# Two-stage start of the first feed-forward stage, and state-space terms in nine pieces

## The edit

Start: the weights of chunk 0 are loaded after the first two token tiles rather than after four; GpSimd splits their gate part and their up part apart, each with a semaphore of its own, and the first product waits for the gate part alone. VectorE computes the statistics of token tiles 2 and 3 after it has normalised tiles 0 and 1 rather than before, and splits the transposed tiles 0 and 1 before the variance of 2 and 3. Between: the state-space terms ahead of the Cauchy matmuls are nine pieces, one after each of the chunks 0 to 8. End of the half: the Cauchy matmuls stand behind the last chunk's product and write another bank, and roots and phases stand behind the second layer norm.

```diff
--- before.py
+++ after.py
@@ -217,6 +217,8 @@
     bias_loaded = sem("bias_loaded")
     gu_hi_done = sem("gu_hi_done")
     gu_ready = sem("gu_ready")
+    gate_hi_done = sem("gate_hi_done")
+    gate_ready = sem("gate_ready")
     gu_used = sem("gu_used")
     wait_passed = sem("wait_passed")
     silu_done = sem("silu_done")
@@ -291,10 +293,13 @@
             sp.wait_ge(gu_ready, seen * 2 + i + 1)
             sp.dma_start(gu_stage[:, i], w_gu[f]).then_inc(gu_loaded[i], 16)
 
-        for t in range(TH):
+        for t in range(2):
             load_x(t)
         sp.dma_start(ident[:, :], ident_dram).then_inc(ident_loaded, 16)
-        ffn_tiles(sp, 0, load_gu, 0, 1)
+        load_gu(0, 0, 0)
+        for t in range(2, TH):
+            load_x(t)
+        load_gu(1, 1, 0)
         for t in range(TH, NT):
             load_x(t)
 
@@ -336,6 +341,16 @@
                 pool.wait_ge(gu_hi_done, n + 1)
                 nc.gpsimd.tensor_tensor(gu_lo[:, i], gu_stage[:, i], as_f32(gu_hi[:, i]),
                                         ALU.subtract).then_inc(gu_ready, 1)
+
+            def split_first():
+
+                pool.wait_ge(gu_loaded[0], 16)
+                for m, hi_done, ready in ((0, gate_hi_done, gate_ready), (1, gu_hi_done, gu_ready)):
+                    nc.gpsimd.tensor_scalar(gu_hi[:, 0, m], gu_stage[:, 0, m], 1.0, 1.0,
+                                            ALU.mult, ALU.mult).then_inc(hi_done, 1)
+                    pool.wait_ge(hi_done, 1)
+                    nc.gpsimd.tensor_tensor(gu_lo[:, 0, m], gu_stage[:, 0, m], as_f32(gu_hi[:, 0, m]),
+                                            ALU.subtract).then_inc(ready, 1)
             if half:
 
                 ffn_tiles(pool, half, split_gu, 0, 2)
@@ -348,7 +363,9 @@
                                             ALU.subtract).then_inc(comb_ready, 1)
                     ffn_tiles(pool, half, split_gu, 2 + k, 3 + k)
             else:
-                ffn_tiles(pool, half, split_gu)
+                split_first()
+                split_gu(1, 1, 0)
+                ffn_tiles(pool, half, split_gu, 1)
             for c in range(NF):
                 n = half * NF + c
                 i = n % 2
@@ -433,8 +450,10 @@
                                  ACT.Copy).then_inc(hwT_hi_done, 1)
 
         sqrt_var(0, slice(0, 2))
+        for t in range(2):
+            xT_evac(t, D + t)
         sqrt_var(1, slice(2, TH))
-        for t in range(TH):
+        for t in range(2, TH):
             xT_evac(t, D + t)
         ffn(0)
         sqrt_var(2)
@@ -537,11 +556,14 @@
                 dve.wait_ge(h_hi_done, n + 1)
                 nc.vector.tensor_tensor(hT_lo[:, f], work[:, 2 + i], as_f32(hT_hi[:, f]),
                                         ALU.subtract).then_inc(h_lo_done, 1)
-            cuts = [0, *sorted(between), NF // 2 + 1]
-            for first, end in zip(cuts, cuts[1:]):
-                if first in between:
-                    between[first]()
-                ffn_tiles(dve, half, h_tile, first, end)
+            if not between:
+                ffn_tiles(dve, half, h_tile)
+                return
+            for f in range(NF):
+                n = half * NF + f
+                if f:
+                    between[f - 1]()
+                h_tile(f, n % 2, n // 2)
 
         def keep(t):
 
@@ -567,7 +589,6 @@
         def step_size():
 
 
-            dve.wait_ge(s4_loaded, 160)
             xx, n, r, poly = (ex[:, i:i + 1] for i in range(4))
             link(nc.vector.tensor_scalar(xx, sm[:, 8:9], -1.0, None, ALU.mult))
             link(nc.vector.tensor_scalar(n, xx, 1.4426950408889634, 1.5 * 2 ** 23, ALU.mult, ALU.add))
@@ -580,7 +601,7 @@
                 link(nc.vector.tensor_scalar(poly, poly, r, coef, ALU.mult, ALU.add))
             link(nc.vector.tensor_scalar(sm[:, 9:10], poly, as_f32(exi[:, :]), 2.0, ALU.mult, ALU.mult))
 
-        def cauchy_d():
+        def cauchy_real():
 
 
             link(nc.vector.tensor_scalar(sm[:, 11:12], sm[:, 0:1], -1.0, None, ALU.mult))
@@ -588,26 +609,42 @@
             link(nc.vector.tensor_tensor(sm[:, 10:11], sm[:, 11:12], sm[:, 9:10], ALU.subtract))
             link(nc.vector.tensor_scalar(dr, one_m, sm[:, 9:10], None, ALU.mult))
             link(nc.vector.scalar_tensor_tensor(dr, one_p, sm[:, 11:12], dr, ALU.mult, ALU.add))
+
+        def cauchy_imag():
+
             link(nc.vector.scalar_tensor_tensor(dr, w_im, sm[:, 1:2], dr, ALU.mult, ALU.add))
             link(nc.vector.tensor_scalar(di, w_im, sm[:, 10:11], None, ALU.mult))
             link(nc.vector.scalar_tensor_tensor(di, one_p, bb[:, 4:5], di, ALU.mult, ALU.add))
 
-        def cauchy_inverse():
+        def cauchy_square():
 
             link(nc.vector.tensor_tensor(sq, dr, dr, ALU.mult))
             link(nc.vector.tensor_tensor(one_m, di, di, ALU.mult))
+
+        def cauchy_sum():
+
             link(nc.vector.tensor_tensor(sq, sq, one_m, ALU.add))
+
+        def cauchy_reciprocal():
+
             link(nc.vector.reciprocal(sq, sq))
+
+        def cauchy_inverse():
+
             nc.vector.tensor_tensor(dr, dr, sq, ALU.mult)
             link(nc.vector.scalar_tensor_tensor(di, di, -1.0, sq, ALU.mult, ALU.mult))
-
-        def cauchy_numerators():
-
+            dve.sem_inc(cauchy_in, 1)
+
+        def input_weights():
+
+            dve.wait_ge(s4_loaded, 160)
             for c in range(2):
                 link(nc.vector.tensor_tensor(sq[:, 0:NS], vcs[:, c * NS:(c + 1) * NS], bps[:, :], ALU.mult))
                 link(nc.vector.tensor_reduce(bb[:, 2 * c:2 * c + 1], sq[:, 0:NS], AX_X, ALU.add))
             nc.vector.tensor_copy(bb[:, 1:2], sm[:, 2:3])
             link(nc.vector.tensor_copy(bb[:, 3:4], sm[:, 3:4]))
+
+        def cauchy_numerators():
 
             for n, a in enumerate((6, 4)):
                 re, im = sm[:, a:a + 1], sm[:, a + 1:a + 2]
@@ -619,12 +656,11 @@
                                                     ALU.mult, ALU.subtract))
             nc.vector.tensor_scalar(vv[:, 8:12], vv[:, 4:8], -1.0, None, ALU.mult)
             link(nc.vector.tensor_copy(vv[:, 12:16], vv[:, 0:4]))
-            dve.sem_inc(cauchy_in, 1)
 
         def roots():
 
             dve.wait_ge(cauchy_done, 1)
-            nc.vector.tensor_copy(A[:, :, :], banks[:, D, 0:KD * 8].rearrange("p (t c) -> p t c",
+            nc.vector.tensor_copy(A[:, :, :], banks[:, G + 2, 0:KD * 8].rearrange("p (t c) -> p t c",
                                                                                t=KD)).then_inc(cauchy_read, 1)
             dve.wait_ge(cauchy_read, 1)
             wr, wi = omc[:, 0, :], omc[:, 1, :]
@@ -766,20 +802,22 @@
         first, second = range(0, 2), range(2, TH)
         load_stats(first)
         variance(first)
-        load_stats(second)
         inverse_deviation(0, first)
         normalise(first)
+        load_stats(second)
+        for t in first:
+            xT_evac(t, D + t)
         variance(second)
         inverse_deviation(1, second)
-        for t in first:
-            xT_evac(t, D + t)
         normalise(second)
         for t in second:
             xT_evac(t, D + t)
-        ffn(0, {1: step_size, 2: cauchy_d, 3: cauchy_inverse, 4: cauchy_numerators, 5: roots})
-        phases()
+        ffn(0, [input_weights, cauchy_numerators, step_size, cauchy_real, cauchy_imag, cauchy_square, cauchy_sum,
+                cauchy_reciprocal, cauchy_inverse, lambda: None])
         load_stats(range(TH, NT))
         norm(2, range(TH, NT))
+        roots()
+        phases()
         for t in range(TH, NT):
             xT_evac(t, G + t - TH)
         toeplitz()
@@ -921,25 +959,26 @@
         for t in range(2):
             transposes(t, D + t)
         warm_up(WARM_UP[1])
-        pe.wait_ge(gu_ready, 3)
+        pe.wait_ge(gate_ready, 1)
         first_tile(0, 0)
         for t in range(2, TH):
             transposes(t, D + t)
+        pe.wait_ge(gu_ready, 3)
         first_tile(1, 0)
         first_tile(0, 1)
         first_tile(1, 1).then_inc(gu_used, 1)
         gate_up(0)(1, 1, 0)
-        ffn_tiles(pe, 0, gate_up(0), 1, 5)
+        ffn_tiles(pe, 0, gate_up(0), 1)
 
         pe.wait_ge(cauchy_in, 1)
+        pe.wait_ge(h_done, NF + 1)
         for t in range(KD):
-            out = banks[:, D, 8 * t:8 * t + 8]
+            out = banks[:, G + 2, 8 * t:8 * t + 8]
             nc.tensor.matmul(out, s4[0:NS, 3, t * P:(t + 1) * P], vv[:, 0:8], start=True, stop=False)
             ins = nc.tensor.matmul(out, s4[0:NS, 4, t * P:(t + 1) * P], vv[:, 8:16], start=False, stop=True)
         ins.then_inc(cauchy_done, 1)
-        ffn_tiles(pe, 0, gate_up(0), 5, 6)
+        down(0, range(0, 6))
         pe.wait_ge(cauchy_read, 1)
-        down(0, range(0, 6))
         for t in range(TH, NT):
             transposes(t, G + t - TH)
         down(0, range(6, 8))
```

## The computation

```python
x = L0_attn_u                                   # 4 x 256 x 512
xn = _layernorm(x)
x = x + s4(xn) + ffn(xn)                        # layer 0
xn = _layernorm(x)
x = x + attention(xn) + experts(xn)             # layer 1
...
# ffn: up = xn @ W_up.T; gate = silu(xn @ W_gate.T); y = (gate * up) @ W_down.T     (1376 wide)
# s4, its kernel K from 64 complex states, 512 roots of unity:
Omega = jnp.exp(-2j * jnp.pi * (jnp.arange(L) / L))
g = 2.0 / step * ((1.0 - Omega) / (1.0 + Omega))
c = 2.0 / (1.0 + Omega)
denom = g[:, None] - Lambda[None, :]
cauchy = lambda v: (v[None, :] / denom).sum(-1)
k00 = cauchy(Ct.conj() * B); k01 = cauchy(Ct.conj() * p)
k10 = cauchy(q.conj() * B);  k11 = cauchy(q.conj() * p)
at_roots = c * (k00 - k01 * (1.0 / (1.0 + k11)) * k10)
K = jnp.fft.ifft(at_roots, L).real
y = causal_convolution(u, K) + D[0] * u
```

## Baseline

| | |
|---|---|
| time, median of 3 runs | 1138.69 us (1138.59 to 1138.97) |
| profiled execution: time, span | 1136.44 us, 1134.6 us |
| busy share of the span: PE, DVE, ACT, POOL | 98%, 59%, 39%, 65% |
| share of the chain that ended last: PE, DVE | 91%, 5% |
| stretch 0 to 10 us: PE busy, granted clock | 5.58 us, 1.00 |
| stretch 10 to 18 us: PE busy, granted clock | 6.24 us, 0.59 |
| stretch 50 to 75 us: PE busy, granted clock | 18.68 us, 0.93 |
| stretch 75 to 100 us: PE busy, granted clock | 25.00 us, 1.00 |

### Profiler output for the unedited kernel

One profiled execution on the slowest core, in us unless ns is written; L12 is line 12 of the kernel. 1 busy time (PEld: TensorE's weight loads), 2 busy tenths in 40 slices (PEclk: granted clock), 3 DMA queues, 4 the chain that ended last, 5 costly groups with the idle time before them and its releaser, 6 DMA issues.

```text
span 1134.6 us, 19577 instructions
## 1 busy us (share of the span) xinstructions
PE 1110.3 (98%) x5822; PEld 952.0 (84%) x5822; DVE 669.0 (59%) x1650; ACT 446.2 (39%) x1290; POOL 742.7 (65%) x1107
## 2 busy tenths in 40 slices
PE   7979999989999999999999999999999999999998
PEld 7768888888778888888888888888888888888887
DVE  5777255383667547645665565467456745665575
ACT  2221133122354434543444444344434543444452
POOL 3654487794487757765785687667757766785562
PEclk8999999999999999999999999999999999999999
DMA  6212322301011101110111021011101110111001
GB/s 213 93 63 68 140 93 74 103 25 56 19 39 56 38 21 56 38 38 18 55 37 55 18 66 45 18 51 41 37 18 55 37 37 18 55 37 56 5 16 74
DMA packets 24825, 59.12 MB, mean 52 GB/s; under 512 B 3536, under 2 KB 3856, under 8 KB 24656
## 3 DMA queue, kind: packets, MB, share of 16 engines
q1 hardware_dynamic: 24784, 58.61, 16.0%
HBM read 56.50 MB, written 2.10 MB: 52 GB/s over the span
## 4 chain that ended last, share of the span: by engine, by line
PE 91%; DVE 5%; ACT 1%; issue 1%; POOL 1%; DMA 1%; SPq 0%; DVEq 0%; ACTq 0%; POOLq 0%
PE banks L173 27%; PE banks L175 27%; PE banks L174 27%; PE banks L1474 4%; PE banks L1465 2%; PE banks L1490 2%; DVE work L510 1%; PE banks L822 0%; PE banks L905 0%; DVE mixed L561 0%; DMA acc<-in_x 0%; DVE xT_lo L527 0%; PE banks L950 0%; DVE s L600 0%; DVE hT_lo L538 0%
## 5 line engine op out<-in xcount | busy, mean ns | idle before, releaser
L1196 POOL TENSOR_SCALAR prob<-prob,inv 128x128 f32<-128x128 f32 x128 | 48.0, 375 | 235.7 <-DVE inv L1406 235.7
L1171 POOL TENSOR_TENSOR form_lo<-wqk_stage,form_hi 128x256 fp32r<-128x256 f32 x192 | 141.7, 738 | 16.0
L1419 DVE TENSOR_TENSOR acc<-acc,banks 128x512 f32<-128x512 f32 x128 | 87.6, 685 | 81.2 <-PE banks L175 80.1
L1378 ACT ACTIVATE prob<-prob,top 128x128 f32<-128x128 f32 (+1 forms) x256 | 115.0, 453 | 32.8 <-DVE top L1400 32.7
L173 PE MATMUL banks<-tT_hi,form_hi 128*128 128x512 f32 x256 | 105.0, 410 | 0.0
L1400 DVE CUSTOM_DVE_ANT_0 prob<-banks,mask 128x128 f32<-128x128 f32 (+1 forms) x256 | 80.9, 353 | 36.8 <-PE banks L175 36.3
L175 PE MATMUL banks<-tT_hi,form_lo 128*128 128x512 f32 x256 | 100.1, 391 | 0.0
L173 PE MATMUL banks<-wv_hi,xT_hi 128*128 128x512 f32 x256 | 100.1, 391 | 0.0
L174 PE MATMUL banks<-tT_lo,form_hi 128*128 128x512 f32 x256 | 99.8, 390 | 0.0
L175 PE MATMUL banks<-wv_hi,xT_lo 128*128 128x512 f32 x256 | 99.6, 389 | 0.0
L174 PE MATMUL banks<-wv_lo,xT_hi 128*128 128x512 f32 x256 | 99.6, 389 | 0.0
(11 more groups left out here) (265 smaller groups left out, 3106.8 us busy)
## 6 DMA issues: line engine op xcount, KB each, us to landing
wqk_stage<-in_w_qk SPq DMA_DIRECT2D x32, 512.0 KB, 3.3
gu_stage<-in_w_gu SPq DMA_DIRECT2D x22, 512.0 KB, 3.4
wvo_stage<-in_w_v SPq DMA_DIRECT2D x32, 256.0 KB, 3.6
wvo_stage<-in_w_o SPq DMA_DIRECT2D x32, 256.0 KB, 2.7
wd_stage<-in_w_down SPq DMA_DIRECT2D x22, 256.0 KB, 2.7
acc<-in_x SPq DMA_DIRECT2D x8, 256.0 KB, 4.9
out<-acc SPq DMA_DIRECT2D x8, 256.0 KB, 2.0
tab<-in_w_comb SPq DMA_DIRECT2D x1, 1300.0 KB, 6.4
```

The source lines that it names most:

```text
L1171: nc.gpsimd.tensor_tensor(form_lo[:, part], src[:, :], as_f32(form_hi[:, part]), ALU.subtract).then_inc(form_ready, 1)
L1196: nc.gpsimd.tensor_scalar(prob[:, i, 0:P], prob[:, i, 0:P], inv[:, i, 0:1], 1.0, ALU.mult, ALU.mult)
L1378: ins = nc.scalar.activation(pr, pr, ACT.Exp, bias=top[:, n % 2, r:r + 1], scale=-1.0, accum_out=total[:, n % 2, r:r + 1])
L1419: nc.vector.tensor_tensor(acc[:, t, :], acc[:, t, :], turn_bank(steps, step), ALU.add).then_inc(w_added, 1)
```

## Timing with the edit

The kernel needs nearly the same time, 0.44% less.

The changed kernel takes 1133.68 us (median of 6 runs, 1133.13 to 1134.19), against 1138.83 us for the kernel before in the same comparison. The ratio is 0.9956, with a 95% interval of 0.9945 to 0.9968: about 5.0 us faster, within 3.6 to 6.3 us. The forecast was 9.5 us.

A forecast was written before the change was run, and what follows sets the result against it. The prediction took TensorE (98% busy) to bound the kernel and summed 6.3 + 1.4 + 2.5 - 0.7 = 9.5 us, so 1138.7 - 9.5 = 1129.2 us, range 1126.0 to 1132.8 us.

The forecast's parts named there:

- That TensorE bounds the kernel and only its idle time can be won: Whole kernel: TensorE is 98% busy, so the change gains only TensorE's idle time plus clock lost behind an idle stretch.
- The start: Launch start: statistics of tiles 2 and 3 leave the chain, weights and warm-up matmuls come earlier; 2.5 us gained.
- The chunks: Middle of the half: all 6.3 us of TensorE's waits for VectorE's multiplication gained, plus 1.4 us of lower clock.
- The long wait of 5.7 us and the slow matmuls behind it: TensorE's wait during cauchy_inverse goes, and some seven passes behind it at 0.43 against 0.23 us, worth 1.4 us.
- The new wait behind the half: Ahead of the Toeplitz matmuls: roots and phases now precede the second half's split, charged 0.7 us of new wait.
- That the gain lasts to the end: Behind this stage: nothing waits for a fixed time, so the gain should last to the end.
- That VectorE might fall behind in every chunk: Chunks: short stalls drop TensorE's clock, twelve microseconds of losses, about 1141.5 us; chance of slower 0.02.

## Looking back

### Why the prediction was too high: the direction held, two steps missed in size

The main cause of the measured outcome: spreading the state-space work and moving the start did remove TensorE's long wait, but VectorE's operations stood still while GpSimd subtracted the rest parts of the weights, so that 2.7 us of waits stayed between chunks and the chain behind the half made a new wait of 2.6 us. With the gate and up subtractions left out in the first half the kernel took 1128.96 us, with the down subtractions left out 1129.79 us, and with both 1126.12 us, against 1133.68 us for the changed kernel and 1138.5 to 1139.0 us for the kernel before.

**That TensorE bounds the kernel and only its idle time can be won** held. The profiles show a lead of 4.5 us at the Toeplitz matmuls, about 109 us into the launch (113.45 after 108.92 us), and the times differ by 5.0 us (3.6 to 6.3).

**The start, forecast at 2.5 us,** held in size: VectorE's first multiplication of a product came at 23.15 instead of 25.83 us, 2.7 us earlier, and the start alone in the kernel before gave 2.4 us (1138.51 to 1136.10 us). The way there was not quite as told. The first product was forecast 3 to 4 us earlier and came 6.7 us earlier (10.85 instead of 17.57 us), but then TensorE waited 3.0 us for the second pair of token tiles. Behind that wait the granted clock was 0.50 from 16 to 18 us, which is 1.2 GHz:

```profile
16.00:18.00 2.00, 2.00 (x11) 2.00 (x10) 0.86 (x2) 1.38 (x3) 0.00 (x0) 0.50 0.95 268
```

(That is the changed kernel; the columns are the stretch in us, the busy time of TensorE, weight loads, VectorE, ScalarE and GpSimd, then the granted clock, the DMA share and GB/s.) One operation on 128 x 2 numbers took 2.21 us on the way to that second pair, next to neighbours of 0.16 us, and ended within 0.02 us of a subtraction of GpSimd:

```profile
12.28 0.16 DVE L522 TENSOR_TENSOR ln<-ln 128x2 f32<-128x2 f32 x1
12.32 2.34 POOL L342 TENSOR_TENSOR gu_lo<-gu_stage,gu_hi 128x1024 fp32r<-128x1024 f32 x1
12.47 2.21 DVE L523 TENSOR_SCALAR ln<-ln 128x2 f32<-128x2 f32 x1
```

So 2.5 us was right partly by luck: a larger lead of the first product and a wait that the forecast did not price set each other off.

**The chunks, forecast at 7.7 us (all 6.3 us of waits and 1.4 us of lower clock),** gave 4.7 us in the two traces. This is the first step that failed: it took the whole 6.3 us of waits as gained, and 2.7 us stayed, in three waits that with their uncounted edges cost up to 3.8 us. The argument was that VectorE may lag about 4 us and that no piece holds more than one long operation. It priced VectorE's load by the pieces and did not add the standstills. The kernel before already showed them: a rest subtraction of GpSimd takes 2.39 to 2.71 us in each chunk of 5.5 us, and of two VectorE operations of one form the one that met it took 2.50 us instead of 0.48 us.

```profile
46.14 0.48 DVE L589 TENSOR_SCALAR s<-s,sm 64x512 f32<-64x512 f32 x1
48.40 2.71 POOL L337 TENSOR_TENSOR gu_lo<-gu_stage,gu_hi 128x1024 fp32r<-128x1024 f32 x1
48.89 2.50 DVE L592 TENSOR_SCALAR s<-s,sm 64x512 f32<-64x512 f32 x1
```

In the changed kernel VectorE meets GpSimd's splitting in nearly every chunk, in five of the nine pieces and otherwise in its own splitting of the product, and the lag piles up: the second to fourth multiplications stand 9.0 and 7.4 us apart (28.68, 37.66, 45.03 us), where a chunk takes TensorE 5.5 us, and behind the fourth comes the longest of the three waits. cauchy_numerators, between the second and the third, took 5.2 us in the changed kernel, and 2.2 us once the subtraction was left out. Without the gate and up subtractions the chunks took 55.57 us instead of 59.37 us.

The long wait of 5.7 us and the slow matmuls behind it did go, as forecast: the granted clock was 1.00 from 50 to 75 us, where it had been 0.93. What this is worth depends on the launch. With the new start alone, and so the long wait still there, the clock of 50 to 75 us was 0.86 in the traced launch and the chunks took 65.47 us instead of 64.05 us; against that launch the spreading gained 6.1 us and not 4.7 us. The forecast of 7.7 us is missed against both.

**The new wait behind the half, forecast at 0.7 us,** cost 2.8 us. This is the second step that failed, and its mis-sized term is roots: taken as 5 us from the place where it ran before, it took 10.1 us in its new place. Before, it ran from 85.6 to 90.6 us, when GpSimd was idle from 85.1 to 92.9 us; now it runs beside the splitting of the down weights. Of its 39 small operations four ran into a subtraction each and ended with it, at 1.04 to 1.28 us instead of 0.16; three more ended with GpSimd's copies of 0.62 to 0.66 us, at 0.46 to 0.55 us. Together these seven make up the 5.1 us. The rest of the chain got shorter at the same time, phases from 5.4 to 4.1 us and the layer norm from 9.1 to 8.7 us, which is why the wait grew by less than roots did. With the down subtractions left out roots took 5.9 us, the wait was gone, and the stretch from the first down product to the Toeplitz matmuls fell from 26.40 to 23.67 us, as in the kernel before (23.57). The order was not seen to matter: with roots and phases ahead of the layer norm the time was 1133.79 us, and a wait stood ahead of the transposes (3.5 us) instead.

**That the gain lasts to the end** held within what the traces show: the spans of the two traced launches are 1134.6 and 1130.8 us, 3.8 us apart, after 4.5 us at the Toeplitz matmuls. The 0.7 us between was not traced to a place.

**That VectorE might fall behind in every chunk** was named as the way to be slower; it fell behind, but by three waits of 1.5 us at most, and the granted clock did not drop behind them (1.00 in every stretch from 22 us on to 115 us). The time given for that case has a small slip: twelve microseconds on 1129.2 us are 1141.2 us, not 1141.5 us.

The Trainium skill bears on this in "SBUF — State Buffer", section "SBUF: two separate sides": VectorE and GpSimd share one pair of ports as an exclusive lock, taken for a whole instruction by a VectorE operation in a 2-port mode or, against a GpSimd operation that reads SBUF, by one with two SBUF inputs; whichever comes second blocks fully. The traces agree: a VectorE operation on 64 x 2 elements that took 0.21 us elsewhere took 2.43 us and ended within 0.01 us of GpSimd's subtraction. By that rule the price of a standstill does not depend on the size of the VectorE operation, only on how much of GpSimd's instruction is left; the rows agree, since 64 x 2 elements waited out a subtraction of 2.39 us and 128 x 4 elements one of 1.28 us, as 64 x 512 did one of 2.71 us.

Left open: whether another order of the pieces, with the operations that stall placed beside no subtraction, would keep the full gain. It was not tried. The start's own standstill (2.21 us) was not taken away by any run.

### What to carry to other kernels

Before small operations are moved into a gap of one engine, look at what the engine does that its operations stood still for (here GpSimd, for VectorE), and price each chain by its operations plus the remaining time of the other's instruction at each meeting; a duration read where the neighbour was idle is a lower bound. A chain of small operations slips past none of them: each of GpSimd's seven instructions beside roots caught one of its 39 operations, and the chain took 10.1 us instead of 5.0 us. And when two pieces of work stand in one chain that feeds two consumers, swapping them may only move the wait, from 2.6 us ahead of one product to 3.5 us ahead of the other here. A single traced launch can also misprice what is removed: the same wait was followed by 5 slow steps of TensorE in one launch and by 12 in another, 1.4 us apart.

### What the runs showed of the hardware

- Not every operation is caught. In the changed kernel two neighbours ran beside the same subtraction of GpSimd (40.17 to 42.87 us); the first has one tensor input and one column, the second has two tensor inputs:

```profile
40.17 2.70 POOL L342 TENSOR_TENSOR gu_lo<-gu_stage,gu_hi 128x1024 fp32r<-128x1024 f32 x1
...
40.90 0.14 DVE L595 TENSOR_SCALAR ex<-ex 64x1 f32<-64x1 f32 x1
41.08 1.81 DVE L596 SCALAR_TENSOR_TENSOR ex<-ex 64x1 f32<-64x1 f32 x1
```

- The clock at the start differs from launch to launch of the same code. The changed kernel with roots and phases put back ahead of the layer norm has the same instructions as the changed kernel in its first 80 us; in its profiled execution the granted clock was 1.00 from 16 to 18 us, where the changed kernel's was 0.50, and the first product was read at 22.40 instead of 23.15 us:

```profile
16.00:18.00 2.00, 2.00 (x18) 1.96 (x19) 1.08 (x3) 1.36 (x3) 0.00 (x0) 1.00 0.64 191
```

  The time of one kernel differs with its mean granted clock as well: without the down subtractions the launch with a mean granted clock of 1.000 took 1126.11 us, the others with 0.995 to 0.997 took 1128.0 to 1131.2 us.
- The cost of the clock behind one and the same wait (5.7 us, for the same multiplication) differed by 1.4 us between two traced launches: 5 matmul steps of 0.43 us in the kernel before, 12 with the start alone, where 0.23 us is the undisturbed step.
